# Two kernel stages joined into one program per engine, with the next stage's first loads issued inside the last one

## The chip, the core and the metric

The kernel runs on one core of one Trainium2 chip. The metric is the device time of one execution in microseconds; the number to forecast is the median over several executions. The engines that matter here are TensorE (PE, with PEld its weight loads), VectorE (DVE), ScalarE (ACT), GpSimd (POOL) and SyncE (SP), whose program here issues nearly every DMA.

## What is computed

The reference is one transformer layer on x of shape (4, 1024, 256): linear attention with 16 heads of 64, a layer norm, then a block of latent attention (16 heads of 16, causal softmax) and a mixture of experts, and a last layer norm. The change touches only the middle:

```python
kv_lat = xn @ W_kvd
q_lat = xn @ W_qd
k = (kv_lat @ W_ku).reshape(B, S, NH, HH)
q = (q_lat @ W_qu).reshape(B, S, NH, HH)
v = (kv_lat @ W_vu).reshape(B, S, NH, HD)
q_rope = rope(q_lat @ W_ropeq); k_rope = rope(xn @ W_ropek)
scores = einsum('bqhd,bkhd->bhqk', [q, q_rope], [k, k_rope]) * scale, causal
probs = softmax(scores); y = einsum('bhqk,bkhd->bqhd', probs, v)
```

(The lines on rope and on the scores are drawn together here.)

## The kernel before

The program is five functions in a row, each of which opens a block with one program per engine. At the end of a block every engine waits for all the others, so nothing of the next function starts before the last one is finished, its DMAs included.

**`latent_projections`** (block at L578) goes through the four batches of 1024 tokens. For a batch, PE turns the normalised rows (L800), projects them (L810, L826) into a ring of four PSUM tiles, ACT and DVE cut keys, rotated keys, queries and rotated queries (K, KR, Q, QR) each into three bf16 parts (high on ACT L683, middle on DVE L757 and L760, low on POOL L657), and SP stores them to HBM: three DMAs for each of the four (L609) and one DMA for the values (L616), so 13 stores a batch. SP issues in the order of its program: K, KR, the next batch's input, values, Q, QR. A store is issued when POOL has made its low part. At the end SP waits until all stores have landed (L626, L627).

**`softmax_attention`** (block at L914) works on 16 head groups: four groups of four heads for each batch. One group needs seven loads (L936, L938), issued by `load(b, g)` on SP: for the queries and for the keys a tile of 96 rows, written by three DMAs of 48, 32 and 16 rows of 8 KB each, the first with an outer dimension of three, the second of two (three or two copies or parts of 16 rows); and one DMA for the values. A 97th to 99th row of the keys' tile holds ones, written by POOL (L1000); the same rows of the queries' tile hold the negated row maxima in three parts, so that one matmul gives score minus maximum.

The order within a group is written out by hand. A first pass of 24 units finds the maxima: PE multiplies (L1129, and L1132 for the causal mask), DVE reduces (L1042). POOL negates and splits the maxima (L1008 to L1017), PE turns them (L1149), ACT copies them out (L1076), and SP sends them to the 97th to 99th rows by three small DMAs (`store_maxima`, L943 to L946). The second pass of 12 steps multiplies again (L1183, L1186), ACT takes the exponent (L1095), and PE forms the weighted sum of values (L1169). Units of the next groups are woven into the steps of the running one. At the start there is nothing to weave into, so PE and DVE do all 24 units of group 0 and 12 of group 1 first; then PE waits for the three small DMAs of group 0 (L1178) and the steps begin. SP's program is: loads of groups 0, 1 and 2; `store_maxima` of group 0; then for each group the load of the group three ahead, two stores of results (L952) and `store_maxima` of the next group.

After that follow the output projection with the router, and the experts.

Of the kernel before, what the change touches and what calls it, by code (L numbers as in the profile page):

```python
# [8 lines left out]

# [13 lines left out]
P = 128  # L23
B, S, D = 4, 1024, 256
# [505 lines left out]
def latent_projections(nc, x1, w_ln1, W_kvd, W_qd, W_ku, W_qu, W_vu, W_ropeq, W_ropek, rope, qp, kp, v_dram):  # L530
# [11 lines left out]
    with ExitStack() as ctx:  # L542
        def sb(name, shape, dt=F32):
            return ctx.enter_context(nc.sbuf_tensor("lp_" + name, shape, dt))

        def sem(name):
            return ctx.enter_context(nc.semaphore("lp_" + name))

        ident = sb("ident2", [P, P])
        stage = sb("stage", [P, 3, P])  # L550
        stage_r = sb("stage_r", [P, DC, P])
        w_lat = sb("w_lat", [P, DC, P])
        w_rk = sb("w_rk", [P, DC, P])
        w_up = sb("w_up", [P, 3, P])
        w_v = sb("w_v", [P, D])
        ln1 = sb("ln1", [P, DC])
        cos, sin = sb("cos", [P, S]), sb("sin", [P, S])
        xin, xn = sb("xin", [P, ST, D]), sb("xn", [P, ST, D])
        ssq, rms, rn = sb("ssq", [P, ST]), sb("rms", [P, ST]), sb("rn", [P, ST])
        inv_d, half, eps = sb("inv_d", [P, ST]), sb("half", [P, ST]), sb("eps2", [P, ST])  # L560
        xT = sb("xnT", [P, DC, S])
        lat = sb("lat", [P, S])
        rot, t1, t2 = sb("rot", [P, 2, S]), sb("t1", [P, S]), sb("t2", [P, S])
        r1 = sb("r1", [P, 4, S])
        part = sb("part", [P, 4, 3, S], BF16)
        vs = sb("vs", [P, ST, MH, VW])
        ring = [ctx.enter_context(nc.psum_tensor(f"lp_ps{i}", [P, S], F32)) for i in range(4)]

        w_in, x_in = sem("w2_in"), sem("x1_in")
        part_out = [sem(f"part_out{j}") for j in range(4)]  # L570
        v_out, turn = sem("v_out"), sem("turn")
        const_ready, w_ready = sem("const2_ready"), sem("w2_ready")
        pe_done, act_rel, dve_rel = sem("pe_done"), sem("act_rel"), sem("dve_rel")
        h_ready, r1_ready, m_ready, l_ready = sem("hi_ready"), sem("r1_ready"), sem("mid_ready"), sem("lo_ready")
        rope_step, rot_ready = sem("rope_step"), sem("rot_ready")
        sq_ready, rms_step, rn_step, xn_ready = sem("sq_ready"), sem("rms_step"), sem("rn_step"), sem("xn_ready")

        block = ctx.enter_context(nc.Block())  # L578

        @block.sync  # L580
        def _(sp):
            sp.dma_start(xin[:], x1[0].rearrange("(s t) d -> t s d", t=P)).then_inc(x_in, DMA)
            sp.dma_start(ln1[:], w_ln1.rearrange("(c p) -> p c", p=P), allow_slow_non_contiguous=True).then_inc(w_in, DMA)
            sp.dma_start(w_lat[:, :, 0:LAT], W_kvd.rearrange("(c p) l -> p c l", p=P)).then_inc(w_in, DMA)
            sp.dma_start(w_lat[:, :, LAT:P], W_qd.rearrange("(c p) l -> p c l", p=P)).then_inc(w_in, DMA)
            sp.dma_start(stage_r[:], W_ropek.rearrange("(c p) n -> p c n", p=P)).then_inc(w_in, DMA)
            for i, (rows, w) in enumerate(((slice(0, LAT), W_ku), (slice(LAT, P), W_qu), (slice(LAT, P), W_ropeq))):
                sp.dma_start(stage[rows, i, :], w).then_inc(w_in, DMA)
            sp.wait_ge(const_ready, 1)
            sp.dma_start(w_v[0:LAT, :], W_vu).then_inc(w_in, DMA)  # L590
            for i, table in enumerate((cos, sin)):
                sp.dma_start(table[:], rope[i].unsqueeze(1).broadcast_to([ROPE_W, MH, S])).then_inc(w_in, DMA)
            for j in range(4):
                sp.sem_inc(part_out[j], 1)
            sp.sem_inc(v_out, 1)

            def load_x(b):

                sp.wait_ge(xn_ready, b * ST)
                sp.sem_inc(turn, 1)  # L600
                sp.dma_start(xin[:], x1[b].rearrange("(s t) d -> t s d", t=P)).then_inc(x_in, DMA)

            def batch(b, last):
                def store(j):
                    dst = (kp, kp, qp, qp)[j]
                    rows = slice(P * (j % 2), P * (j % 2) + P)
                    sp.wait_ge(l_ready, b * 4 + (j + 1))
                    for i in range(3):
                        sp.dma_start(dst[b, i, rows, :], part[:, j, i, :]).then_inc(part_out[j], DMA)  # L609

                store(K)
                store(KR)
                if not last:
                    load_x(b + 2)
                sp.wait_ge(act_rel, b * 5 + 5)
                sp.dma_start(v_dram[b].rearrange("(s t) d -> t s d", t=P), vs[:].rearrange("p s h m -> p s (h m)")).then_inc(v_out, DMA)  # L616
                store(Q)
                store(QR)

            load_x(1)  # L620
            with sp.Fori(0, B - 2) as b:
                batch(b, False)
            batch(B - 2, True)
            batch(B - 1, True)
            for j in range(4):
                sp.wait_ge(part_out[j], B * PARTS + 1)  # L626
            sp.wait_ge(v_out, B * DMA + 1)  # L627

        @block.gpsimd
        def _(pool):  # L630
            pool.memset(w_v[:], 0.0).then_inc(const_ready, 1)
            pool.memset(w_up[:], 0.0).then_inc(const_ready, 1)
            pool.memset(ident[:], 0.0).then_inc(const_ready, 1)
            pool.memset(inv_d[:], 1.0 / D).then_inc(const_ready, 1)
            pool.memset(half[:], 0.5).then_inc(const_ready, 1)
            pool.memset(eps[:], RMS_EPS).then_inc(const_ready, 1)
            pool.memset(vs[:], 0.0).then_inc(const_ready, 1)
            pool.wait_ge(const_ready, 7)
            pool.memset(vs[:, :, :, MHD], 1.0).then_inc(const_ready, 1)
            pool.affine_select(out=ident[:], in_=ident[:], compare_op=ALU.not_equal, fill=1.0, base=0,  # L640
                               pattern=[[-1, P]], channel_multiplier=1).then_inc(const_ready, 1)

            def norm(b):

                pool.wait_ge(sq_ready, b * ST + ST)
                pool.tensor_tensor(rms[:], ssq[:], inv_d[:], ALU.mult).then_inc(rms_step, 1)
                pool.wait_ge(rms_step, b * 3 + 1)
                pool.tensor_tensor(rms[:], rms[:], half[:], ALU.pow).then_inc(rms_step, 1)
                pool.wait_ge(rms_step, b * 3 + 2)
                pool.tensor_tensor(rms[:], rms[:], eps[:], ALU.add).then_inc(rms_step, 1)  # L650

            def batch(b, last):
                for j in range(4):
                    if j == 0 and not last:
                        norm(b + 1)
                    pool.wait_ge(m_ready, b * 4 + (j + 1))
                    pool.tensor_tensor(part[:, j, 2, :], r1[:, j, :], part[:, j, 1, :], ALU.subtract).then_inc(l_ready, 1)  # L657

            norm(0)
            with pool.Fori(0, B - 1) as b:  # L660
                batch(b, False)
            batch(B - 1, True)

        @block.scalar
        def _(act):
            def squares(b):
                act.wait_ge(x_in, b * DMA + DMA)
                for s in range(ST):
                    nc.scalar.activation(xn[:, s, :], xin[:, s, :], ACT.Square, accum_out=ssq[:, s:s + 1]).then_inc(sq_ready, 1)

            def transposed(b):
                for i in range(2):
                    act.wait_ge(pe_done, b * PEN + (i + 1))
                    nc.scalar.copy(xT[:, :, i * HALF:(i + 1) * HALF],
                                   ring[(TR0 + i) % 3][:].rearrange("p (c t) -> p c t", c=DC)).then_inc(act_rel, 1)

            squares(0)
            transposed(0)
            act.wait_ge(const_ready, 9)

            def high(b, j, src):
                act.wait_ge(part_out[j], b * PARTS + 1)
                nc.scalar.copy(part[:, j, 0, :], src).then_inc(h_ready, 1)  # L683

            def batch(b, last):
                act.wait_ge(pe_done, b * PEN + (PE0 + LATENT + 1))
                nc.scalar.copy(lat[:], ring[3][:]).then_inc(act_rel, 1)
                if not last:
                    act.wait_ge(rms_step, b * 3 + 3)
                    squares(b + 1)  # L690
# [1297 lines left out]
```

## Time and profile before

| what | us |
|---|---|
| median of 3 runs | 1749.18 (1745.73 to 1749.61) |
| the profiled execution | 1750.52, of which its span (first to last instruction) is 1748.8 |
| PE busy, share of the span | 1495.9 (86%) |
| DVE busy | 1013.9 (58%) |
| ACT busy | 744.0 (43%) |
| POOL busy | 336.1 (19%) |

Times of instructions are microseconds from the start of the span. Busy shares are averages over five unlike functions: the first ends at about 563 us, the latent projections run to about 704 us, the softmax attention to about 1280 us. What a change at the border of two functions is worth is read at that border: what each engine did last, what it waited for, and which wait ended last.

### The profile page before, as it was taken

To read this page: it belongs to the slowest core of one execution; us is meant where nothing else is said; L and a number is where in the kernel's file an instruction comes from. 1 tells how busy PE (TensorE), PEld (TensorE's weight loads), DVE (VectorE), ACT (ScalarE), POOL (GpSimd) and SP (SyncE) were. 2 spreads that over 40 slices of the span, in tenths; PEclk is the share of its full clock that TensorE was granted. 3 is DMA by queue.
4 is the path that set the end of the run, shared out by engine and by line. 5 is a ranking of instruction groups with operands and counts; after the bars stand their busy time and mean duration, and the time that the engine had idled before them with its cause. 6 is when DMAs were issued, how large, how long until landed. Compare 5 with 4: busy or idle time off the path is not lost. (4 is left out here: it accounts for less than half of the span.)

```text
span 1748.8 us, 27506 instructions
## 1 busy us (share of the span) xinstructions
PE 1495.9 (86%) x8921; PEld 996.0 (57%) x8921; DVE 1013.9 (58%) x1799; ACT 744.0 (43%) x1770; POOL 336.1 (19%) x402
## 2 busy tenths in 40 slices
PE   6999999999996585299999999995968858999993
PEld 5677777777765342134444434442326747888882
DVE  6546445455442478286767757763505555657876
ACT  3512421421410343026676656663754423455643
POOL 3100100100101244300000000000005647504336
PEclk9999999999988788569999999997988969999997
DMA  4000100100101375542343433464025503535424
GB/s 135 25 25 1 48 24 0 48 24 0 49 1 50 94 251 213 127 100 63 82 92 73 100 74 74 94 217 112 16 81 185 182 23 121 172 104 158 151 89 137
DMA packets 119410, 157.95 MB, mean 90 GB/s; under 512 B 14336, under 2 KB 92544, under 8 KB 116224
## 3 DMA queue, kind: packets, MB, share of 16 engines
q1 hardware_dynamic: 113152, 139.67, 27.7%
q0 software_dynamic: 6144, 16.79, 3.1%
q8 instruction: 68, 1.11, 0.3%
q14 instruction: 46, 0.38, 0.1%
HBM read 89.97 MB, written 66.06 MB: 89 GB/s over the span
## 5 line engine op out<-in xcount | busy, mean ns | idle before, releaser
L1042 DVE TENSOR_REDUCE sm_mx<-sm_psMax 128x2 f32<-128x1024 f32 (+3 forms) x384 | 354.1, 954 | 200.3 <-PE sm_psMax L1132 115.9
L1095 ACT ACTIVATE sm_pt<-sm_psS 128x512 f32<-128x512 f32 (+3 forms) x768 | 327.9, 494 | 190.9 <-PE sm_psS L1186 149.4
L1129 PE MATMUL sm_psMax<-sm_ks,sm_qs 96*128 96x512 bf16 (+3 forms) x768 | 218.2, 348 | 49.5 <-DMA sm_vp<-v_rows 44.0
L1183 PE MATMUL sm_psS<-sm_qs,sm_ks 99*128 99x512 bf16 (+3 forms) x768 | 216.0, 334 | 28.2 <-DMA sm_qs<-sm_mt 21.2
L1183 PEld LDWEIGHTS sm_psS<-sm_qs,sm_ks 99*128 99x128 bf16 x768 | 69.4, 98 | 200.6 <-ACT sm_pt L1095 131.8
L1169 PE MATMUL psO<-sm_pt,sm_vp 128*32 128x512 f32 (+3 forms) x1536 | 163.9, 499 | 3.0 <-ACT sm_yb L1081 2.1
L1129 PEld LDWEIGHTS sm_psMax<-sm_ks,sm_qs 96*128 96x128 bf16 x768 | 73.4, 102 | 107.6 <-issue 50.3
L513 PE MATMUL psX<-kx,qf 128*128 128x256 f32 x512 | 116.4, 390 | 0.0
L461 PE MATMUL psX<-xs,kf 128*128 128x257 f32 x512 | 115.9, 380 | 0.0
L513 PEld LDWEIGHTS psX<-kx,qf 128*128 128x128 f32 x512 | 100.2, 196 | 15.1
L1132 PE MATMUL sm_psMax<-sm_mask,sm_ident 128*128 128x128 bf16 x512 | 108.1, 230 | 0.0
L1186 PE MATMUL sm_psS<-sm_mask_t,sm_ident 128*128 128x128 bf16 x512 | 105.6, 223 | 0.0
L461 PEld LDWEIGHTS psX<-xs,kf 128*128 128x128 f32 x512 | 96.5, 190 | 13.9
L1008 POOL TENSOR_TENSOR sm_neg<-sm_zero,sm_mx 128x32 f32<-128x32 f32 x16 | 4.3, 267 | 511.9 <-DVE sm_mx L1047 511.9
L235 ACT ACTIVATE ke<-psQ,bq_c 128x512 f32<-128x512 f32 x64 | 44.1, 690 | 116.2 <-PE psQ L400 111.9
L1747 ACT ACTIVATE ex_silu<-ex_psG 128x256 f32<-128x256 f32 x108 | 41.5, 384 | 121.5 <-PE ex_psG L1899 121.5
L1790 DVE TENSOR_TENSOR ex_hidden<-ex_silu,ex_psG 128x256 f32<-128x256 f32 x108 | 44.6, 413 | 78.6 <-ACT ex_silu L1747 78.6
L218 ACT ACTIVATE ke<-ku,neg 128x512 f32<-128x512 f32 x64 | 45.9, 723 | 101.3 <-DVE ku L317 101.3
L1709 POOL DMA_INDIRECT ex_y_back<-y_slots,slot_of x64 | 62.1, 970 | 139.3 <-DMA y_slots<-ex_y_rows 121.1
L1897 PE MATMUL ex_psG<-gate_up_hi,ex_xT_hi 128*128 (+1 forms) x216 | 86.3, 400 | 0.5 <-DVE ex_xT_lo L1783 0.5
L1898 PE MATMUL ex_psG<-gate_up_lo,ex_xT_hi 128*128 (+1 forms) x216 | 86.2, 399 | 0.0
L1899 PE MATMUL ex_psG<-gate_up_hi,ex_xT_lo 128*128 (+1 forms) x216 | 85.9, 397 | 0.0
(254 smaller groups left out, 2847.5 us busy)
## 6 DMA issues: line engine op xcount, KB each, us to landing
x_slots<-sm_clear SPq DMA_DIRECT2D x2, 4864.0 KB, 21.5
ex_xg<-x_slots SPq DMA_DIRECT2D x76, 128.0 KB, 2.1
y_slots<-ex_y_rows SPq DMA_DIRECT2D x76, 128.0 KB, 1.7
v_rows<-lp_vs SPq DMA_DIRECT2D x4, 2048.0 KB, 9.5
sm_vp<-v_rows SPq DMA_DIRECT2D x16, 512.0 KB
y_cols<-sm_yb SPq DMA_DIRECT2D x32, 256.0 KB, 2.3
rt_yT<-y_cols SPq DMA_DIRECT2D x8, 1024.0 KB, 6.7
k_parts<-lp_part SPq DMA_DIRECT2D x24, 256.0 KB, 2.4
```

What stands on the lines that cost most here:

```text
L461: last = pe.matmul(psX[i % 2][:, 0:XW], kf[:, t, s * P:(s + 1) * P], xs[:, t, :], start=t == 0, stop=t == ST - 1)
L513: last = pe.matmul(psX[i % 2][:, 0:D], qf[:, p, t * P:(t + 1) * P], mm[:, p, :], start=p == 0, stop=p == PAIRS - 1)
L1042: dve.tensor_reduce(mx[par][:, part, i, 2 * jj:2 * jj + 2], psA[u % 2][:, :, 0:w], AX.X, ALU.max).then_inc(max_used, 1)
L1095: nc.scalar.activation(pt[k % 3][:, j, 0:n], psB[(k * GH + j) % 3][:, 0:n], ACT.Exp).then_inc(e_ready, 1)
L1129: last = pe.matmul(psA[u % 2][:, a, 0:w], q[0:QK_ROWS, j, i * P:(i + 1) * P], kk[0:QK_ROWS, j, part * HALF:part * HALF + w], start=True, s ...
L1132: last = pe.matmul(psA[u % 2][:, a, w - P:w], ident[:], mask[:], start=False, stop=True)
L1169: last = pe.matmul(psO[VW * j:VW * (j + 1), q0 - HALF * qh:HALF], vp[g % NG][:, i, VW * j:VW * (j + 1)], pt[k % 3][:, j, 0:n], start=i == ...
L1183: done = pe.matmul(psB[(k * GH + j) % 3][:, 0:n], ks[g][:, j, i * P:(i + 1) * P], qs[g][:, j, q0:q0 + n], start=True, stop=not diagonal)
L1186: done = pe.matmul(psB[(k * GH + j) % 3][:, 0:P], ident[:], mask_t[:], start=False, stop=True)
L1897: pe.matmul(psG[n % 2][:], xT_hi[:, n % 2, c, :], hi, start=c == 0, stop=False)
L1898: pe.matmul(psG[n % 2][:], xT_hi[:, n % 2, c, :], lo, start=False, stop=False)
L1899: last = pe.matmul(psG[n % 2][:], xT_lo[:, n % 2, c, :], hi, start=False, stop=c == DC - 1)
```

## The change

`latent_projections` and `softmax_attention` no longer open blocks of their own. Each returns one function per engine, and a new function `latent_and_softmax` opens a single block in which every engine runs its part of the first and then its part of the second. Beyond that:

- SP issues the loads of groups 0, 1 and 2 (all of batch 0) between the stores of the third batch and those of the fourth (`early(sp)`, which is `load_first`). Ahead of them it sends the rows of ones by four DMAs from a small tile. It first waits for constants and for stores that were made long before.
- POOL makes the softmax constants early (`prepare`, after the first norm). The four memsets of the keys' rows of ones are gone; one memset of 3 x 1024 takes their place.
- The barrier between the two stages is replaced by waits of PE and ACT on counters of the first stage, because the PSUM ring and the tile `pt` are shared: `r1`, `t1` and `t2` of the first stage lie in `pt`, and the PSUM tiles of the second lie on those of the first, in another order.
- SP's waits for all stores of the first stage stay where they were, at the end of its first part, and so stand ahead of `store_maxima` of group 0.

```diff
+    def sync(sp, early):
         ...
+        load_x(1)
+        with sp.Fori(0, B - 2) as b:
+            batch(b, False)
+        for j in range(4):
+            sp.wait_ge(part_out[j], PARTS + 1)
+        sp.wait_ge(v_out, DMA + 1)
+        batch(B - 2, True)
+        early(sp)
+        batch(B - 1, True)
+        for j in range(4):
+            sp.wait_ge(part_out[j], B * PARTS + 1)
+        sp.wait_ge(v_out, B * DMA + 1)
...
+        norm(0)
+        early(pool)
+        with pool.Fori(0, B - 1) as b:
+            batch(b, False)
...
+    def load_first(sp):
+        sp.wait_ge(const_ready, 8)
+        for i in range(NG):
+            sp.dma_start(ks[i][QK_ROWS:ROWS], ones[:].unsqueeze(1).broadcast_to([ROWS - QK_ROWS, GH, S])).then_inc(ones_ready, DMA)
+        for g in range(3):
+            load(sp, 0, g)
...
+    def sync(sp):
         ...
+        store_maxima(0, -1)
+
+        def group(b, g, last):
...
-            for i in range(NG):
-                pool.memset(ks[i][QK_ROWS:ROWS], 1.0).then_inc(ones_ready, 1)
-                pool.wait_ge(ones_ready, i + 1)
...
+        pool.memset(ones[:], 1.0).then_inc(const_ready, 1)
...
+    def scalar(act):
+        act.wait_ge(latent.l_ready, 4 * B)
+        act.sem_inc(e_ready, 3)
...
+    def tensor(pe):
+        pe.sem_inc(pv_done, 3)
+        pe.wait_ge(const_ready, 7)
+        pe.wait_ge(latent.act_rel, 5 * B)
...
+        pe.wait_ge(ones_ready, NG * DMA)
+        pe.wait_ge(latent.dve_rel, 4 * B + 1)
...
+        @block.sync
+        def _(sp):
+            latent.sync(sp, softmax.load_first)
+            softmax.sync(sp)
```

The other engines' parts are joined in the same way; the instructions of the loops are the same as before.

## Rows read from the trace of the kernel before

**Rows 1.** PE's timeline around the border (start, length, then idle time and releaser).
```profile
683.30 3.70 PE L810 MATMUL lp_ps<-lp_lat,lp_w_up 128*128 128x512 f32 x8 [0.47 <-DVE lp_r L757]
730.98 0.27 PE L1129 MATMUL sm_psMax<-sm_ks,sm_qs 96*128 96x128 bf16 x1 [43.98 <-DMA sm_vp<-v_rows]
...
768.39 0.63 PE L1183 MATMUL sm_psS<-sm_qs,sm_ks 99*128 99x512 bf16 x1
```

**Rows 2.** Stage table: us, busy PE, PEld, DVE, ACT, POOL, clock, DMA share, GB/s.
```profile
690.00:705.00 15.00, 0.00 (x0) 0.00 (x0) 7.11 (x7) 1.04 (x1) 4.66 (x5) 0.50 0.82 298
705.00:731.00 26.00, 0.02 (x1) 0.05 (x2) 0.00 (x0) 0.00 (x0) 15.22 (x10) 0.50 0.70 132
731.00:769.00 38.00, 32.33 (x128) 12.59 (x129) 31.58 (x37) 0.26 (x1) 1.26 (x5) 0.50 0.37 90
```

**Rows 3.** Timelines of DVE, POOL and ACT around the border.
```profile
697.71 0.69 DVE L760 CAST lp_part<-lp_r 128x1024 bf16<-128x1024 f32 x1
...
596.14 0.20 POOL L646 TENSOR_TENSOR lp_rms<-lp_ssq,lp_inv_d 128x8 f32<-128x8 f32 x1 [21.53 <-ACT lp_xn L669]
...
698.48 2.12 POOL L657 TENSOR_TENSOR lp_part<-lp_r,lp_part 128x1024 bf16<-128x1024 f32 x1 [5.89 <-DVE lp_part L760]
...
706.40 14.20 POOL L1000 MEMSET sm_ks<- 3x4096 bf16 x4
...
761.55 0.26 ACT L1076 CAST sm_mt<-sm_psMax 96x128 bf16<-96x128 f32 x1 [65.13 <-PE sm_psMax L1149]
```

**Rows 4.** SP's timeline of DMA issues (start, length of the issuing, how many).
```profile
677.03 1.30 SPq L609 DMA_DIRECT2D q_parts<-lp_part  x3
...
687.12 4.05 SPq L609 DMA_DIRECT2D k_parts<-lp_part  x6
...
704.72 2.06 SPq L936 DMA_DIRECT2D sm_qs<-q_parts  x3
...
708.86 14.48 SPq L936 DMA_DIRECT2D sm_qs<-q_parts  x3
...
725.24 16.60 SPq L936 DMA_DIRECT2D sm_qs<-q_parts  x3
...
743.27 0.42 SPq L938 DMA_DIRECT2D sm_vp<-v_rows  x1
761.84 1.88 SPq L946 DMA_DIRECT2D sm_qs<-sm_mt  x3
...
837.51 2.30 SPq L936 DMA_DIRECT2D sm_qs<-q_parts  x3
...
846.74 8.91 SPq L952 DMA_DIRECT2D y_cols<-sm_yb  x1
...
1185.08 14.42 SPq L952 DMA_DIRECT2D y_cols<-sm_yb  x1
```

**Rows 5.** Stage table, columns as in rows 2: the traffic of stores, then of loads.
```profile
688.00:704.00 16.00, 0.00 (x0) 0.00 (x0) 9.08 (x8) 1.04 (x1) 6.09 (x3) 0.56 0.89 327
...
708.00:716.00 8.00, 0.00 (x0) 0.00 (x0) 0.00 (x0) 0.00 (x0) 7.88 (x3) 0.50 1.03 169
716.00:724.00 8.00, 0.00 (x0) 0.00 (x0) 0.00 (x0) 0.00 (x0) 4.54 (x2) 0.50 0.28 74
...
750.00:756.00 6.00, 5.44 (x19) 1.50 (x18) 5.62 (x6) 0.00 (x0) 0.00 (x0) 0.50 0.19 67
756.00:760.00 4.00, 3.39 (x21) 1.97 (x20) 3.08 (x6) 0.00 (x0) 1.26 (x5) 0.50 0.13 50
760.00:764.00 4.00, 3.27 (x14) 1.32 (x12) 2.60 (x3) 0.26 (x1) 0.00 (x0) 0.50 0.09 30
```

**Rows 6.** DMA view: packets of 688 to 704 us; a small DMA's KB and landing.
```profile
DMA packets 2761, 5.23 MB, mean 327 GB/s; under 512 B 208, under 2 KB 208, under 8 KB 2761
...
sm_qs<-sm_mt SPq DMA_DIRECT2D x45, 8.0 KB, 2.3
```

**Rows 7.** Waits from 560 us to 1300 us: us in total, times, longest.
```profile
PE sm_psS L1183 <- DMA sm_qs<-sm_mt: 21.2, 1, 21.2
```

More of the change, by code:

```diff
@@ new lines, in sync, with store_maxima, store_y @@
+    def sync(sp):
+        for i in range(2):
+            sp.sem_inc(y_out[i], 1)
+        def store_maxima(b, g):
+            sp.wait_ge(mt_copied, at(b, g, 1, 2))
+            dst, src = qs[(g + 1) % NG], mt[(g + 1) % 2]
+            for part in range(3):
+                sp.dma_start(dst[QK_ROWS + part:QK_ROWS + part + 1].rearrange("p h (i t) -> p (h i) t", t=P),
+                             src[part * 32:(part + 1) * 32, :]).then_inc(m_in, DMA)
+        def store_y(b, g, qh):
+            sp.wait_ge(y_copied, at(b, g, 2, qh + 1))
+            sp.sem_inc(y_turn, 1)
+            sp.dma_start(y_dram[b, qh, g], yb[qh][:]).then_inc(y_out[qh], DMA)
+        store_maxima(0, -1)
+        def group(b, g, last):
+            if not (last and g == NG - 1):
+                sp.wait_ge(pv_done, at(b, g, SN, 3))
+            if not (last and g > 0):
+                load(sp, b, g + 3)
+            store_y(b, g, 0)
+            if not (last and g == NG - 1):
+                store_maxima(b, g)
+            store_y(b, g, 1)
+        with sp.Fori(0, B - 1) as b:
+            for g in range(NG):
+                group(b, g, False)
+        sp.wait_ge(clear_ready, 1)
+        for rows in slots:
+            n_rows = rows.shape[0] // P
+            sp.dma_start(rows.rearrange("(n p) d -> p n d", p=P),
+                         clear[:].unsqueeze(1).broadcast_to([P, n_rows, D])).then_inc(cleared, DMA)
+        for g in range(NG):
+            group(B - 1, g, True)
+        for i in range(2):
+            sp.wait_ge(y_out[i], B * NG * DMA + 1)
+        sp.wait_ge(cleared, len(slots) * DMA)
@@ new lines, in gpsimd, with negate, done, group @@
+    def gpsimd(pool):
+        def negate(b, g, par):
+            def done(n):
+                return at(b, g, 5, n)
+            pool.wait_ge(mx_ready, at(b, g, 1, 1))
+            pool.tensor_tensor(neg[par][:].rearrange("p (j i) -> p j i", j=GH), zero[:].rearrange("p (j i) -> p j i", j=GH),
+                               mx[par][:, 0].rearrange("p i j -> p j i"), ALU.subtract).then_inc(neg_step, 1)
+            pool.wait_ge(neg_step, done(1))
+            pool.tensor_tensor(nb[par][:, HI], neg[par][:], zero[:], ALU.add).then_inc(neg_step, 1)
+            pool.wait_ge(neg_step, done(2))
+            pool.tensor_tensor(rem[par][:], neg[par][:], nb[par][:, HI], ALU.subtract).then_inc(neg_step, 1)
+            pool.wait_ge(neg_step, done(3))
+            pool.tensor_tensor(nb[par][:, MID], rem[par][:], zero[:], ALU.add).then_inc(neg_step, 1)
+            pool.wait_ge(neg_step, done(4))
+            pool.tensor_tensor(nb[par][:, LO], rem[par][:], nb[par][:, MID], ALU.subtract).then_inc(neg_step, 1)
+        negate(0, 0, 0)
+        def group(b, g, last):
+            if not (last and g == NG - 1):
+                negate(b, g + 1, (g + 1) % 2)
+        with pool.Fori(0, B - 1) as b:
+            for g in range(NG):
+                group(b, g, False)
+        for g in range(NG):
+            group(B - 1, g, True)
@@ new lines, in vector, with unit, group @@
+    def vector(dve):
+        dve.sem_inc(max_used, 2)
+        def unit(b, g, u):
+            g, par = g, g % 2
+            i, jj, part = Y_UNITS[u]
+            if u == 0 and not (isinstance(b, int) and b == 0 and g < 2):
+                dve.wait_ge(neg_step, at(b, g - 2, 5, 1))
+            w = P * (i + 1) - HALF * part if part == i // 4 else HALF
+            dve.wait_ge(max_ready, at(b, g, UN, u + 1))
+            dve.tensor_reduce(mx[par][:, part, i, 2 * jj:2 * jj + 2], psA[u % 2][:, :, 0:w],
+                              AX.X, ALU.max).then_inc(max_used, 1)
+            if u == UN - 1:
+                dve.wait_ge(max_used, at(b, g, UN, UN + 2))
+                dve.tensor_tensor(mx[par][:, 0, 4:ST], mx[par][:, 0, 4:ST], mx[par][:, 1, 4:ST],
+                                  ALU.max).then_inc(mx_ready, 1)
+        for u in range(UN):
+            unit(0, 0, u)
+        for u in range(UN // 2):
+            unit(0, 1, u)
+        def group(b, g, last):
+            for k in range(SN):
+                ahead, us = (1, (12 + 2 * k, 13 + 2 * k)) if k < 6 else (2, (2 * k - 12, 2 * k - 11))
+                if not (last and g + ahead >= NG):
+                    for u in us:
+                        unit(b, g + ahead, u)
+        with dve.Fori(0, B - 1) as b:
+            for g in range(NG):
+                group(b, g, False)
+        for g in range(NG):
+            group(B - 1, g, True)
@@ new lines, in scalar, with copy_maxima, copy_y, group @@
+    def scalar(act):
+        act.wait_ge(latent.l_ready, 4 * B)
+        act.sem_inc(e_ready, 3)
+        def copy_maxima(b, g):
+            par = (g + 1) % 2
+            act.wait_ge(mt_ready, at(b, g, 1, 2))
+            nc.scalar.copy(mt[par][:], psM[0:QK_ROWS, 0, 0:P]).then_inc(mt_copied, 1)
+        def copy_y(b, g, qh):
+            act.wait_ge(pv_done, at(b, g, SN, (SN if qh else 4) + 3))
+            act.wait_ge(y_out[qh], at(b, g, DMA, 1))
+            nc.scalar.copy(yb[qh][:], psO[:]).then_inc(y_copied, 1)
+        copy_maxima(0, -1)
+        def group(b, g, first, last):
+            for k, (qh, i) in enumerate(Y_STEPS):
+                q0 = max(HALF * qh, P * i)
+                n = HALF * (qh + 1) - q0
+                if k == 9 and not (last and g == NG - 1):
+                    copy_maxima(b, g)
+                for j in range(GH):
+                    act.wait_ge(s_ready, at(b, g, EN, k * GH + j + 1))
+                    if j == 0:
+                        act.wait_ge(pv_done, at(b, g, SN, k + 1))
+                    nc.scalar.activation(pt[:, k % 3, j, 0:n], psB[(k * GH + j) % 3][:, 0:n], ACT.Exp).then_inc(e_ready, 1)
+                    if j == 1 and k == 1 and not (first and g == 0):
+                        copy_y(b, g - 1, 1)
+                    if j == 1 and k == 5:
+                        copy_y(b, g, 0)
+        for g in range(NG):
+            group(0, g, True, False)
+        with act.Fori(1, B - 1) as b:
+            for g in range(NG):
+                group(b, g, False, False)
+        for g in range(NG):
+            group(B - 1, g, False, True)
+        copy_y(B - 1, NG - 1, 1)
@@ L954, in _ @@
-            for g in range(3):
-                load(0, g)
-            store_maxima(0, -1)
-            def group(b, g, last):
-                if not (last and g == NG - 1):
-                    sp.wait_ge(pv_done, at(b, g, SN, 3))
-                if not (last and g > 0):
-                    load(b, g + 3)
-                store_y(b, g, 0)
-                if not (last and g == NG - 1):
-                    store_maxima(b, g)
-                store_y(b, g, 1)
-            with sp.Fori(0, B - 1) as b:
-                for g in range(NG):
-                    group(b, g, False)
@@ L1019, in _ @@
-            negate(0, 0, 0)
-            def group(b, g, last):
-                if not (last and g == NG - 1):
-                    negate(b, g + 1, (g + 1) % 2)
-            with pool.Fori(0, B - 1) as b:
-                for g in range(NG):
-                    group(b, g, False)
-            for g in range(NG):
-                group(B - 1, g, True)
+            latent.gpsimd(pool, softmax.prepare)
+            softmax.gpsimd(pool)
+        @block.scalar
+        def _(act):
+            latent.scalar(act)
+            softmax.scalar(act)
@@ L1050, in _ @@
-            for u in range(UN):
-                unit(0, 0, u)
-            for u in range(UN // 2):
-                unit(0, 1, u)
-            def group(b, g, last):
-                for k in range(SN):
-                    ahead, us = (1, (12 + 2 * k, 13 + 2 * k)) if k < 6 else (2, (2 * k - 12, 2 * k - 11))
-                    if not (last and g + ahead >= NG):
-                        for u in us:
-                            unit(b, g + ahead, u)
-            with dve.Fori(0, B - 1) as b:
-                for g in range(NG):
-                    group(b, g, False)
@@ L1197, in _ @@
-            for g in range(NG):
-                group(0, g, True, False)
-            with pe.Fori(1, B - 1) as b:
-                for g in range(NG):
-                    group(b, g, False, False)
-            for g in range(NG):
-                group(B - 1, g, False, True)
-            weighted_sum(B - 1, NG - 1, SN - 1)
+            latent.tensor(pe)
+            softmax.tensor(pe)
 NBLK = B * NH
```

883 lines of the change are left out of this document (399 added, 484 removed).

## The prediction

> **What bounds the kernel now.** The page gives PE 86% of the span, but that is a mean over five stages, so I read the border that the change touches. First the stage table [rows 2]: from 690 to 731 us PE does nothing, for 26 us of that DVE and ACT do nothing either, and the granted clock stands at 0.50, the lower of the two levels. From 731 to 769 us, with DVE busy for 31.58 of 38 us, PE is back, still at 0.50. Then PE's timeline [rows 1]: its last projection ends at 687.0, the first unit of the maxima starts at 730.98, 43.98 us later, released by the load of the values, and the first matmul of the second pass starts at 768.39. So 81 us lie between the two kinds of full work. Then the other engines [rows 3]: DVE's last work of the old stage ends at 698.4, POOL's at 700.6. Last SP's timeline [rows 4]: the loads of group 0 start at 704.72, after the last store has landed and the block has changed. The chain is thus: last split on DVE and POOL, last store landed, first load issued at 704.72, landed 26.3 us later, first pass of 37.4 us, second pass. The change works on its third link.
>
> **The change part by part.** *Constants.* The four memsets of ones (14.20 us on POOL) lay beside the 26.3 us of the load, and nothing waited for them before 768: removing them gains nothing. The early constants, the memsets and selects that take some 2 us ahead of 706.40 and one memset of a quarter of 3.55 us, fall into POOL's idle 21.53 us [rows 3]. Cost nothing; if that cover were gone, 3 us. The four DMAs of ones cost SP's issuing: 1.88 us for three of the like [rows 4], so 2.5 us, all of it ahead of the loads.
>
> *Loads moved ahead.* The third batch's last store is issued by 677.03 + 1.30 = 678.3 [rows 4]. With the DMAs of ones the first load starts at 680.8 where it was 704.72: 23.9 us earlier. The DMA engines are then as empty as they were at 704.72. Bounds for the landing: not before DVE is free at 698.4 would it be of use, and not after the old 730.98. I take the old time to landing, 26.3 us, since both loads start on an empty queue and have the second group's load behind them: 707.1. PE (687.0), DVE (698.4) and POOL (700.6) are free by then, so the first pass runs from 707.1 to 744.5, still at DVE's pace.
>
> *Stores moved behind.* SP issues in order, and the fourth batch's 13 stores now stand behind 21 loads. Nothing of the fourth batch's computing waits for them, since its buffers wait for the third batch's stores, which are ahead of the loads. But SP itself does: it waits for all of them to land, and behind that wait is queued `store_maxima` of group 0, for which PE waits. So I need the time at which the stores land.
>
> Issuing 21 loads took from 704.72 to 743.69, because SP is held at the start of the second and third load (14.48 and 16.60 us for three issues that take 2.06 at first) [rows 4]. The third load thus begins to move at about 725.24 + 16.60 - 2.06 = 739.8. A store right behind a load is held too: the one at 846.74 is through at 855.65, 18.1 us after that load's first issue. Shifted by 23.9 us, the third load begins at 716, and the first of the 13 stores gets through at 734, where it was 687.12. The load itself is not over then. A load has a phase in which all DMA engines are busy (share 1.03, 169 GB/s) and one in which few are (share 0.28, then 0.19 and 0.13 at the end, so two to four of 16) [rows 5]. The last traffic of the third load fades between 760 and 764; I take 762, which becomes 738.1. The 13 stores were 5.23 MB [rows 6] and filled 0.89 of 16 us [rows 5], 14.2 us with every DMA engine full. They are shared out over all the engines, also those that still work on the load, so they are done at 738.1 + 14.2 = 752.3 rather than at 734 + 14.2 = 748.2; I take the later, as the row of the held store shows that stores don't pass a load. With 1.7 us to land (the small DMA's 2.3 us less its issuing), SP goes on at 754.
>
> The fewness of busy DMA engines has a rule to it. The measured 57 us for the three loads, where this estimate gives 69, decides for my sum.
>
> *The wait that takes over.* ACT copies the maxima at 761.81 now, 30.8 us after the first unit [rows 1, 3], so at 737.9 in the new order; the three small DMAs would be ready to go then, but SP comes at 754. Three issues take 1.88 us and the last one lands 2.3 us after its start [rows 4, 6], so 3.6 us in all: 757.6. PE, done with its 36 units at 744.5, waits 13 us and starts the second pass at 757.6 instead of 768.39: **10.8 us earlier**. A wait of this very kind is in the trace already: once PE waits 21.2 us for these small DMAs [rows 7], where SP is held by other traffic. Everything behind keeps its distances: the load of group 3 follows `store_maxima` as before, and the later stages are not touched. What is late next is then nothing at this border but SP's queue.
>
> **Sum.** The profiled execution took 1750.52 us; less 10.8 is 1739.7. It stands 1.3 us over the median of the runs (1749.18), so I predict **1738.4**. Bounds of the unknowns: stores flowing from 734 give SP free at 750, second pass at 753.5, 14.9 us gained, 1734.3. The third load ending at 764 (740.1 shifted) and 16 us for the stores, gaps included, give 757.8, then 761.4, 7.0 us gained, 1742.2. The likeliest case alone is 1734 to 1743.
>
> **The rivals.** *Hidden stores.* If the stores land by 741, SP is in time for the maxima, the second pass starts at 744.5, and the whole head start of 23.9 us stays: 1725.3. For it: in the thin phases 12 to 14 of 16 DMA engines are free [rows 5]. Against it: SP's order, and the store at 846.74 that was held behind a load though most engines were idle. Chance 0.17.
>
> *Given back.* The few busy DMA engines take longer than I count, or the stores slow the load's tail: SP goes on between 760 and 765, and the gain is small or nothing, 1748 in the middle. (The estimate by the Trainium skill's rule, above, ends here.) To this belongs that the change doesn't do what it says, a first load held until the old time, with the same result. Against it: the DMA queue is empty at 680 as at 704. Chance 0.13.
>
> *Slower.* SP is held once more among the 13 stores, at the value store or the first Q store, as the y store at 1185.08 was for 14.42 us [rows 4]. SP would go on at 768.4 and the second pass start at 772, 3.6 us later than now: 1752.8. It decides from SP being free later than 764.8 (768.39 less 3.6). Against it: before, 13 stores in a row were issued without such a stop, and only loads hold SP. Chance 0.08.
>
> **How the numbers follow.** Forecast 0.62, hidden stores 0.17, given back 0.13, slower 0.08. A measurement of this kernel can tell 0.2% from no change, 3.5 us, so faster means below 1745.7: the forecast's whole range and the first rival, with a little of the second, 0.80; same 0.12; slower 0.08. The range takes in the forecast's own and the hidden stores: 1724 to 1744.
>
> **What would show it.** Right: SP's first load at about 681, PE's first unit at about 707 released by a load, the fourth batch's K store held until about 734, SP's wait for the last store ending at about 754, and PE waiting some 13 us for the small DMAs ahead of L1183's counterpart at about 757.6. Wrong in the second step: a first unit after 712, or one that waits for DVE. Wrong in the third: small DMAs sent right after ACT's copy (hidden stores), or later than 765 (slower). The distances behind the start of the second pass should be as before; if they change, the sum is missing a term.

## The result and the profile after

| | us |
|---|---|
| before, 8 runs | 1748.47 (1745.73 to 1749.61) |
| after, 8 runs | 1742.01 (1739.03 to 1745.69) |
| ratio | 0.9956, 95% interval 0.9944 to 0.9967 |
| profiled execution after | 1741.4, span 1739.7 |

The change gains 6.5 us by the medians, 6 to 10 by the interval. The forecast was 1738.4, in a range of 1724 to 1744.

The page of the kernel after, span and busy times: nothing is computed less, only POOL lost its 14.20 us of memsets.
```profile
span 1739.7 us, 27499 instructions
PE 1494.4 (86%) x8921; PEld 996.4 (57%) x8921; DVE 1014.1 (58%) x1799; ACT 743.8 (43%) x1770; POOL 321.9 (19%) x399
```

PE's timeline of the kernel after, at the border (start, length, instruction, then idle time and its releaser); it answers to [rows 1]. The first unit comes 25 us earlier than before; the second pass, 14.4 us earlier, now stands behind a wait for the small DMAs of the maxima.
```profile
681.47 3.70 PE L814 MATMUL lp_ps<-lp_lat,lp_w_up 128*128 128x512 f32 x8 [0.47 <-DVE pt L762]
...
705.78 0.27 PE L1137 MATMUL sm_psMax<-sm_ks,sm_qs 96*128 96x128 bf16 x1 [20.60 <-DMA sm_vp<-v_rows]
...
754.01 0.58 PE L1192 MATMUL sm_psS<-sm_qs,sm_ks 99*128 99x512 bf16 x1 [10.62 <-DMA sm_qs<-sm_mt]
```

SP's timeline of DMA issues after (start, length, how many), which answers to [rows 4]: the four DMAs of ones, three loads of which the second and third are held, the fourth batch's keys, its values and queries, and only then the maxima. The line of 13.66 us is the first of the six key stores by itself: it is through at 731.67. The last line is SP's wait for the stores (total us, times, longest), from the view of waits.
```profile
676.73 3.19 SPq L927 DMA_DIRECT2D sm_ks<-sm_ones  x4
679.96 2.14 SPq L946 DMA_DIRECT2D sm_qs<-q_parts  x3
...
684.00 14.42 SPq L946 DMA_DIRECT2D sm_qs<-q_parts  x3
...
700.32 15.79 SPq L946 DMA_DIRECT2D sm_qs<-q_parts  x3
...
718.01 16.75 SPq L612 DMA_DIRECT2D k_parts<-lp_part  x6
...
718.01 13.66 SPq L612 DMA_DIRECT2D k_parts<-lp_part  x1
...
734.80 0.78 SPq L619 DMA_DIRECT2D v_rows<-lp_vs  x1
735.62 9.16 SPq L612 DMA_DIRECT2D q_parts<-lp_part  x6
750.63 1.87 SPq L960 DMA_DIRECT2D sm_qs<-sm_mt  x3
...
SPq L633 <- DMA q_parts<-lp_part: 5.5, 1, 5.5
```

ACT's timeline after, the copy of the maxima, answers to [rows 3]. They are ready for SP at 736.6; SP sends them at 750.63.
```profile
736.35 0.26 ACT L1084 CAST sm_mt<-sm_psMax 96x128 bf16<-96x128 f32 x1 [41.76 <-PE sm_psMax L1157]
```

The stage table after (us, busy PE, PEld, DVE, ACT, POOL, clock, DMA share, GB/s). Up to 731.5 us SP still holds the first store, so what moves is the third load, at the end on few DMA engines. Then the stores fill all of them until 746 us, a tail of 4 us on few engines follows, and by 750 us nothing is left.
```profile
726.00:731.50 5.50, 4.65 (x16) 1.25 (x14) 5.29 (x5) 0.00 (x0) 0.00 (x0) 0.50 0.16 63
731.50:734.00 2.50, 2.18 (x13) 1.31 (x14) 1.97 (x6) 0.00 (x0) 1.25 (x5) 0.50 0.71 269
734.00:746.00 12.00, 7.60 (x29) 2.77 (x27) 7.70 (x9) 0.26 (x1) 0.00 (x0) 0.50 1.03 383
746.00:750.00 4.00, 0.00 (x0) 0.00 (x0) 0.00 (x0) 0.00 (x0) 0.00 (x0) 0.50 0.15 58
750.00:754.00 4.00, 0.00 (x0) 0.02 (x1) 0.00 (x0) 0.00 (x0) 0.00 (x0) 0.50 0.03 6
```

To see where the gain went (groups counted from 0 to 15) I cut PE's timeline at the same five instructions in each of four traces: the two above and a second one of each kernel (the experiments "before again" and "after again"). Lengths in us; "to the second pass" is from the end of PE's last projection to the start of the second pass.

| | PE's last projection ends at | to the second pass | from there to group 12 | group 12 to 13 | to the router | router to end |
|---|---|---|---|---|---|---|
| before | 687.0 | 81.4 | 385.2 | 52.7 | 97.6 | 445.0 |
| before again | 685.5 | 81.9 | 384.7 | 52.6 | 97.9 | 445.2 |
| after | 685.2 | 68.8 | 385.8 | 56.4 | 97.1 | 446.4 |
| after again | 686.1 | 68.4 | 386.1 | 57.0 | 99.4 | 447.3 |
| means, after less before | -0.6 | -13.0 | +1.0 | +4.0 | +0.5 | +1.8 |

The row of differences adds up to -6.3 us, where the medians give -6.5. So the border gave 13.0 us, 2.2 more than forecast, and later stages took 7.3 back. The largest piece lies between the groups 12 and 13. In PE's timeline (columns as above) the two starts after are these, with a longer wait than in [rows 7]:
```profile
1139.81 0.39 PE L1192 MATMUL sm_psS<-sm_qs,sm_ks 99*128 99x512 bf16 x1
...
1196.23 0.61 PE L1192 MATMUL sm_psS<-sm_qs,sm_ks 99*128 99x512 bf16 x1 [24.92 <-DMA sm_qs<-sm_mt]
```

There SP sends two large stores of zeros (`clear`, which empties the experts' slots), then a load, a result and the maxima, all through one queue. First SP's timeline and the stage table of the kernel before:
```profile
1158.61 9.92 SPq L974 DMA_DIRECT2D x_slots<-sm_clear  x2
1168.58 14.51 SPq L936 DMA_DIRECT2D sm_qs<-q_parts  x3
...
1199.54 2.21 SPq L946 DMA_DIRECT2D sm_qs<-sm_mt  x3
...
1160.61:1180.61 20.00, 19.84 (x158) 8.21 (x157) 14.25 (x17) 13.86 (x31) 1.26 (x5) 1.00 1.09 386
```
and then the same views of the kernel after:
```profile
1144.85 10.77 SPq L986 DMA_DIRECT2D x_slots<-sm_clear  x2
1155.67 17.01 SPq L946 DMA_DIRECT2D sm_qs<-q_parts  x3
...
1190.33 1.84 SPq L960 DMA_DIRECT2D sm_qs<-sm_mt  x3
...
1146.85:1166.85 20.00, 19.84 (x158) 8.22 (x157) 14.25 (x17) 13.86 (x31) 1.26 (x5) 1.00 1.04 347
```
In the same 20 us, from 2 us behind the first issue on and with the engines doing the same work, the zeros run at 347 GB/s instead of 386, and the maxima are sent 45.5 us after the clearing begins instead of 40.9.

### The profile page after: what moved, and what is told of

Read it like the earlier page. It is cut to its first block and busy times, and to the rows that moved or that the text cites. A ratio compares the mean times of both kernels' runs of the same rounds, so it can differ in the third digit from the quotient of the medians.

```text
span 1739.7 us, 27499 instructions
## 1 busy us (share of the span) xinstructions
PE 1494.4 (86%) x8921; PEld 996.4 (57%) x8921; DVE 1014.1 (58%) x1799; ACT 743.8 (43%) x1770; POOL 321.9 (19%) x399
## 5 line engine op out<-in xcount | busy, mean ns | idle before, releaser
L1103 ACT ACTIVATE pt<-sm_psS 128x512 f32<-128x512 f32 (+3 forms) x768 | 328.1, 494 | 205.0 <-PE sm_psS L1195 163.7
L1178 PE MATMUL sm_psO<-pt,sm_vp 128*32 128x512 f32 (+3 forms) x1536 | 164.2, 500 | 3.2 <-ACT sm_yb L1089 2.3
```

The source lines that it names most:

```text
L1103: nc.scalar.activation(pt[:, k % 3, j, 0:n], psB[(k * GH + j) % 3][:, 0:n], ACT.Exp).then_inc(e_ready, 1)
L1178: last = pe.matmul(psO[VW * j:VW * (j + 1), q0 - HALF * qh:HALF], vp[g % NG][:, i, VW * j:VW * (j + 1)], pt[:, k % 3, j, 0:n], start=i == ...
```

## The experiments

Two things were to be settled: what sets the gain at the border, and what took 4 us at the clearing. On the border my theory was that of the prediction: SP stands in its wait for the stores, and these come late because a load keeps few DMA engines busy for long. Rivals: the DMA queue and not SP's order delays the maxima; the joined block alone brings the gain. On the clearing: it is **chance**, different from execution to execution, or it is **layout**: in the joined block the softmax tiles lie behind those of the first stage, which are still in use, and so all have other addresses than before. In the program as built the tile of zeros starts at byte 123904 of each partition before, a multiple of 256, and at 217824 after, 224 bytes behind one.

**After again.** The kernel after, unaltered, beside the kernels that follow.

> The changed kernel once more, unaltered. In the first profile the second pass started 14.4 us earlier than before, but the clearing of x_slots ran at 348 GB/s where it was 387, PE waited 24.9 us for the small DMAs behind it where it had waited 21.2, and the end came only 9.1 us earlier. Theory 'chance': the rate of the clearing changes from one execution to the next; here it may be 387 again, PE waits about 21 us, and the span is about 4 us shorter. Theory 'layout': with the changed placing of the tile of zeros the rate stays near 348 and PE's wait near 25 us. Time by both 1738 to 1744.

Measured: 1742.88 us against 1752.05 for the kernel before on that chip, ratio 0.995 [0.9937, 0.9963]. The zeros go at 347 GB/s again and PE's wait is 25.4 us (21.2 before). Chance becomes unlikely, and the border is the same to half a microsecond (table above).

**Wait moved.** SP's waits for the last stores go behind the maxima of group 0:

```diff
         early(sp)
         batch(B - 1, True)
+
+    def landed(sp):
         for j in range(4):
             sp.wait_ge(part_out[j], B * PARTS + 1)
...
         store_maxima(0, -1)
+        latent.landed(sp)
```

> The changed kernel, with SP's wait for the fourth batch's stores put behind the three small DMAs of group 0 instead of ahead of them. Main theory (SP's order holds the second pass up): SP is free when its last store is issued, at about 744.8, so the small DMAs go 5.5 us earlier, at about 745, and the second pass starts at 748 to 750 instead of 754: 4 to 6 us faster than the changed kernel. Rival (the small DMAs are held by traffic on the DMA engines, whoever issues them when): they land behind the stores all the same, at 753 or later, and the time stays within 1.5 us of the changed kernel.

Measured: 1739.45 us, ratio 0.9929 [0.9916, 0.9942], 3.4 us below the kernel after. SP's and PE's timelines of this kernel:
```profile
737.81 9.26 SPq L612 DMA_DIRECT2D q_parts<-lp_part  x6
747.27 3.25 SPq L962 DMA_DIRECT2D sm_qs<-sm_mt  x3
...
753.48 0.59 PE L1195 MATMUL sm_psS<-sm_qs,sm_ks 99*128 99x512 bf16 x1 [7.85 <-DMA sm_qs<-sm_mt]
```
SP sends the maxima right behind the last store, but they now travel behind the stores' data: from the first issue to the second pass it is 6.2 us instead of 3.4 (750.63 to 754.01 in the kernel after). Counted from the end of the last projection (687.05 here, 685.17 in the kernel after), SP sends them after 60.2 us instead of 65.5, 5.2 sooner; 2.8 of that goes into the longer transfer, and 2.4 are left: the second pass starts 66.4 us behind the projection instead of 68.8. Each theory has a share: the wait held SP, and without it the stores' traffic takes half of that back.

**Loads last.** The joined block is kept, and the loads go behind the fourth batch's stores, as before the change:

```diff
         batch(B - 2, True)
-        early(sp)
         batch(B - 1, True)
+        early(sp)
```

> The joined program alone: the first loads are issued behind the fourth batch's stores, so that only the block border is gone. Main theory (the moved loads carry the gain): SP comes to the loads at about 703 after four DMAs of ones (3.2 us), first unit at about 729, second pass at about 766 to 767 where it was 768.4: within 2 us of the kernel before. Rival (the missing border carries the gain): the second pass starts by 760 and most of the 6 us remain.

Measured: 1757.32 us, ratio 1.0032 [1.002, 1.0045]: slower than before. PE's timeline of this kernel puts the first unit where [rows 1] had it:
```profile
729.92 0.26 PE L1137 MATMUL sm_psMax<-sm_ks,sm_qs 96*128 96x128 bf16 x1 [44.60 <-DMA sm_vp<-v_rows]
```
From the last projection to the second pass it takes 82.0 us, as before the change. So the joined block by itself, with its early constants, brings nothing at the border, and the whole 13 us are the loads' new place. The 5.3 us more than before, where at most 2 were expected, are what the change costs elsewhere: groups 12 to 13 take 56.8 us here too, 4.1 more than before, and the router to the end 446.9, 1.8 more.

**Spread loads.** Each load's DMAs with an outer dimension of three or two become DMAs of 16 rows each, so a load has 13 DMAs instead of 7, with the same bytes:

```diff
-    LOAD = 7 * DMA
+    LOAD = 13 * DMA
...
-        for dst, src, same in ((qs[g], qp, True), (ks[g], kp, False)):
-            for lo, n, part in ((0, 3, HI), (48, 2, MID if same else HI), (80, 1, LO if same else HI)):
-                sp.dma_start(dst[lo:lo + 16 * n].rearrange("p h t -> p (h t)"),
-                             rows(src, part, n, same)).then_inc(load_in[g], DMA)
+        for dst, src, parts in ((qs[g], qp, (HI, HI, HI, MID, MID, LO)), (ks[g], kp, (HI, MID, LO, HI, MID, HI))):
+            for n, part in enumerate(parts):
+                f = src[b, part].rearrange("(d h) t -> d h t", h=MH)[:, GH * g:GH * g + GH, :]
+                sp.dma_start(dst[16 * n:16 * n + 16].rearrange("p h t -> p (h t)"),
+                             f.rearrange("d h t -> d (h t)")).then_inc(load_in[g], DMA)
```

> The changed kernel, with each load's two DMAs of 48 rows and two of 32 rows cut into DMAs of 16 rows, 13 for a load instead of 7, same bytes. Main theory (the first loads and the stores behind them are late because a load's large DMAs run on two or three DMA engines): a load takes 12 to 14 us instead of 25.8, the first pass starts when DVE is free, at about 697, the stores have landed by about 735, and the second pass starts at 735 to 738 instead of 754; the wait behind the clearing is also shorter by 5 to 10 us; 18 to 28 us faster than the changed kernel. Rival (the loads are bound by the rate of HBM at about 170 GB/s, or by SP's issuing): the first unit stays within 4 us of 705.8, and the time within 3 us of the changed kernel, or later for the 6 more issues of a load.

Measured: 1721.94 us, ratio 0.9829 [0.9813, 0.9845], 20.9 us below the kernel after. PE's and SP's timelines and the stage table of this kernel:
```profile
697.04 0.26 PE L1129 MATMUL sm_psMax<-sm_ks,sm_qs 96*128 96x128 bf16 x1 [10.89 <-DVEq L1033]
...
738.28 0.58 PE L1184 MATMUL sm_psS<-sm_qs,sm_ks 99*128 99x512 bf16 x1 [3.63 <-DMA sm_qs<-sm_mt]
...
703.36 11.00 SPq L612 DMA_DIRECT2D k_parts<-lp_part  x6
...
734.90 1.88 SPq L952 DMA_DIRECT2D sm_qs<-sm_mt  x3
...
706.00:720.00 14.00, 11.79 (x41) 3.67 (x40) 12.54 (x14) 0.00 (x0) 0.00 (x0) 0.50 1.07 167
720.00:734.00 14.00, 11.38 (x47) 4.48 (x45) 11.48 (x15) 0.26 (x1) 1.26 (x5) 0.50 1.00 380
```
against the first of these stretches in the kernel after:
```profile
706.00:720.00 14.00, 12.03 (x52) 5.04 (x49) 11.34 (x14) 0.00 (x0) 0.00 (x0) 0.50 0.38 95
```
The first unit is now released by DVE's part of the program: the load is there before DVE is. With all DMA engines at work (share 1.07 instead of 0.38) the same loads and stores are over some 15 us sooner: the stores, at 380 GB/s from 720 to 734 us, have no tail on few engines, so that the tail in the kernel after is the loads' doing. SP is free sooner, and PE's wait for the maxima falls from 10.62 to 3.63 us. The second pass starts 52.1 us after the last projection, 16 us sooner than in the kernel after; the rest of the gain comes from the later groups, whose loads were cut in the same way (groups 12 to 13 take 50.6 us instead of 57.0). The few DMA engines of a load, which the prediction had named, thus cost the border 16 us.
**Two loads ahead.** Only groups 0 and 1 are fetched early; group 2 comes behind the maxima, and the wait for the stores behind that:

```diff
-        for g in range(3):
+        for g in range(2):
             load(sp, 0, g)
...
         store_maxima(0, -1)
+        load(sp, 0, 2)
+        latent.landed(sp)
```

> The changed kernel with only groups 0 and 1 fetched ahead of the fourth batch's stores; group 2 is fetched behind the small DMAs of group 0, and the wait for the stores comes behind that. Main theory (each load in front of the stores delays them by about 18 us): the stores are through SP by about 727 instead of 745 and have landed by about 733, the small DMAs go when ACT has the maxima, at about 737 to 738, and the second pass starts when PE's first pass is over, at about 743 to 745; group 2's load lands at about 762 to 765, where PE wants it at about 762; 6 to 11 us faster than the changed kernel. Rival (group 2's load then comes too late and PE waits for it as long as it did for the stores): the second pass starts at 744 but stops for 8 us or more at the first unit of group 2, and the time stays within 2 us.

Measured: 1740.05 us against 1752.46 before, ratio 0.9922 [0.9908, 0.9937]. PE's timeline of this kernel:
```profile
768.60 0.23 PE L1141 MATMUL sm_psMax<-sm_ks,sm_qs 96*128 96x128 bf16 x1 [3.94 <-DMA sm_vp<-v_rows]
```
The second pass starts 58.4 us after the last projection, 10 us sooner than in the kernel after, and without a wait. But the units of group 2, which are woven into the steps of group 0, now wait for their load, and from the second pass to group 12 it takes 390.9 us instead of 386.1: half of the gain is lost again, 3.94 us of it in this wait. By the medians it is 2.8 us below the kernel after, which ran on another chip. The outcome lies between the theories: order alone frees the border, and the time that the load needs on its few engines shows up one group later.

**Aligned.** In the kernel after, one unused tile of 32 bytes ahead of the softmax tiles puts the tile of zeros on a multiple of 256 again:

```diff
+    sb("pad", [P, 8])
     qs = [sb(f"qs{i}", [ROWS, GH, S], BF16) for i in range(NG)]
```

> The changed kernel with one tile of 32 bytes added ahead of all softmax tiles, so that each of them lies 32 bytes higher, the tile of zeros at a multiple of 256 bytes as in the kernel before instead of 224 bytes behind one. Theory 'layout' (the clearing of x_slots reads the tile of zeros from an unaligned place, and this is what gives 4 us back): the clearing runs at 387 GB/s again instead of 348, its two issues take 9.9 us instead of 10.75, PE's wait behind it falls from 25 to 21 us, and the kernel is 3 to 5 us faster than the changed one. Rival 'order' (the clearing is slower for another reason, say the HBM or SBUF place itself or the program's length): it stays at 348 GB/s, and the time within 1.5 us of the changed kernel.

Measured: 1738.29 us, ratio 0.9918 [0.9904, 0.9932], 4.6 us below the kernel after by the medians. The two ran on different chips, on which the kernel before took 1752.46 us and 1752.05. SP's timeline and the stage table of this kernel at the clearing:
```profile
1144.90 9.95 SPq L987 DMA_DIRECT2D x_slots<-sm_clear  x2
...
1186.39 1.83 SPq L961 DMA_DIRECT2D sm_qs<-sm_mt  x3
...
1146.90:1166.90 20.00, 19.84 (x158) 8.21 (x157) 14.25 (x17) 13.86 (x31) 1.26 (x5) 1.00 1.09 386
```
The zeros run at 386 GB/s, the maxima go out 41.5 us after the clearing begins, and group 12 to 13 takes 52.4 us as in the kernel before.

**Before again, shifted by 224, shifted by 128.** The other direction, on the kernel before: once unaltered, then with an unused tile of 224 bytes ahead of `clear`, then with one of 128 bytes (`[P, 32]`).

```diff
         zero = sb("zero", [P, GH * ST])
+        sb("pad", [P, 56])
         clear = sb("clear", [P, D])
```

> The kernel before once more, for a second profile. Theory 'layout': the clearing runs at 387 GB/s and PE waits 21 us behind it as in the first profile; theory 'chance': the rate differs from the first profile by some per cent. From the start of the router's stage to the end the first profile had 445 us (1303.8 to 1748.8), and those of the changed kernel had 446 to 448: if it is chance, this one lies in between too.

> The kernel before, with 224 bytes of padding ahead of the tile of zeros and nothing else, so that this tile lies 224 bytes behind a multiple of 256, as in the changed kernel. Theory 'layout': the clearing's two issues take 10.75 us instead of 9.9, it runs at about 348 GB/s instead of 387, PE waits 25 us instead of 21 behind it, and the kernel is 3 to 5 us slower than before, though no work is joined or moved. Rival (the slower clearing belongs to the joined program in some other way, and the 32 bytes of the earlier run helped something else): 9.9 us, 387 GB/s, 21 us, same time within 1.5 us.

> The same with 128 bytes of padding: the tile lies 128 bytes behind a multiple of 256, but at a multiple of 64. If what matters is the multiple of 64 bytes: 387 GB/s and 9.9 us. If it is the multiple of 256: a lower rate, between 348 and 387 GB/s or near 348, and up to 4 us more.

Measured: unaltered 1749.51 us (one execution) with 386 GB/s, as in the first trace. Shifted by 224: 1755.85 us against 1750.79, ratio 1.0026 [1.0016, 1.0036], the zeros at 347 GB/s and PE's wait 25.0 us. Shifted by 128 (one execution, 1757.51 us), SP's timeline and the stage table:
```profile
1156.78 10.71 SPq L975 DMA_DIRECT2D x_slots<-sm_clear  x2
...
1158.78:1178.78 20.00, 19.83 (x158) 8.21 (x157) 14.25 (x17) 13.86 (x31) 1.27 (x5) 1.00 1.04 347
```
Layout stands in both directions: two kernels that differ only in where the tile of zeros and the small tiles behind it lie differ by 5 us in their medians, some 4 of them in PE's wait at the clearing. A multiple of 128 doesn't do; of the places measured only the multiple of 256 is quick. The Trainium skill, page "DMA: Bandwidth & Descriptors", section "How a descriptor splits into AXI transactions", has the rule for it: a transaction starts at a multiple of 256 bytes, and a descriptor that doesn't pays for the bytes ahead of it. For a row of 1 KB, estimates from that page are 32 beats when aligned, 36 at an offset of 128 and 39 at 224, so 343 and 317 GB/s from the 386 measured. The run at 128 agrees (347); the one at 224 doesn't (347 too), so there the measurement decides.

**Spread, wait moved and aligned together.** The edits of those three runs in one kernel.

> The three cures together: loads in DMAs of 16 rows, SP's wait for the stores behind the small DMAs, and the softmax tiles 32 bytes higher. Spread loads alone gave 1721.9. If the gains are separate: second pass at about 735 rather than 738.3, since the first pass from 697 lasts 37.4 us and SP is free at about 727 when ACT has the maxima, and 2 to 4 us at the clearing: 1715 to 1719. If the spread loads have already taken what the other two give: 1720 to 1723.

Measured: 1715.1 us, ratio 0.9793 [0.9777, 0.9808], 27.8 us below the kernel after (on another chip) and 37.4 below the one before. PE's timeline and its longest waits for the maxima (total us, times, longest):
```profile
736.42 0.59 PE L1188 MATMUL sm_psS<-sm_qs,sm_ks 99*128 99x512 bf16 x1 [0.74 <-DMA sm_qs<-sm_mt]
...
PE sm_psS L1188 <- DMA sm_qs<-sm_mt: 16.6, 2, 15.8
```
The gains of the three add up nearly (20.9, 3.4 and 4.6 make 28.9); that they do fits the different places in which they lie: the loads' length, SP's order, and the clearing. What is left at the border is 0.74 us; the clearing still makes PE wait 15.8 us.

## Why the prediction held in part

**Constants and rows of ones.** POOL lost its 14.20 us and nothing gained from that, as forecast: with the loads last, the border takes as long as before. The four DMAs took 3.2 us of SP's issuing where I had 2.5.

**Loads moved ahead.** The stage of the profiled execution after starts some 1.8 us earlier than that of before (last projection ending at 685.17 instead of 687.0), so its instants are to be read with 1.8 us added. The first load then starts at 681.8 (forecast 680.8), and the first unit at 707.6 (707.1), released by the load.

**Stores behind the loads.** The first store got through at 731.7 + 1.8 = 733.5 (forecast 734), held as the row of the held y store said. From there the forecast let the stores run on all the DMA engines, with the end set by those that still had the load to finish. That is what the table shows: 12 us at 383 GB/s, then the tail of 4 us at a share of 0.15, which the spread loads do away with. The last data moved at about 750 + 1.8 = 751.8 (752.3). SP was free at 750.6 + 1.8 = 752.4 instead of 754, mostly because it went on some 0.6 us behind the last data where I had 1.7 for the landing.

**The wait that takes over.** PE waited 10.62 us for the maxima where 13 were forecast; the small DMAs took 3.4 us (3.6). The second pass began at 754.0 + 1.8 = 755.8 instead of 757.6, so this term was too small: 12.6 us in the profile, 13.0 over two traces, against 10.8. Of the 1.8 us in the profile, 1.6 are SP's earlier end and 0.2 the small DMAs.

**Everything behind keeps its distances.** This is the step that failed. The prediction had "the later stages are not touched" and named what would show otherwise. The term missing from the sum is the address of the tile of zeros: moved off a multiple of 256 bytes, the clearing costs PE 4 us more, shown in both directions. Another 3 us are spread over the rest (table above); most of it lies between the router and the end, where the unaltered kernel before takes 445 us and every other kernel here 446.4 to 450.3, aligned or not, shifted versions of the kernel before among them. Its cause stays open; no run was made for it, and only two traces of the unaltered kernel before stand against the rest. The forecast time came out 3.6 us too low because these 7.3 us outweigh the 2.2 more at the border and two small gains: the first stages ended 0.6 us sooner, and the median before is 1748.47 over eight executions where the forecast started from 1749.18. That the time lies within the forecast range is thus in part luck, since two errors offset each other: with 10.8 us at the border and the 7.3 given back it would be 1744.2, just outside.

**The rivals.** Hidden stores did not come about: SP came 14 us after the maxima. The kernels with two loads ahead (no wait) and with spread loads (3.63 us) come near it. "Given back" had the right outcome in part, 6.5 of 13 us, by a mechanism that it didn't have: neither the tail of the load nor a load held until the old time, but a stage 400 us later. "Slower" did not happen: SP was held for 13.66 us at the first of the 13 stores, and no later one took more than 2.99 us to issue.

## What to carry to other kernels

When transfers are moved past others in one queue, sum up how long each keeps the queue and on how many DMA engines it runs: here the new place of the loads brought 13 us at the border, and their shape 16 us more. When a change adds, drops or moves tiles, look at where all the others come to lie, and compare the GB/s of the large transfers, not only the stage that was edited. Cutting a trace at the same few instructions in every kernel shows a gain and what is given back as two numbers, where the medians show only their sum.

## What the hardware showed that was not expected

- Stores of 1 KB rows from SBUF to HBM run at 386 GB/s from a tile at a multiple of 256 bytes and at 347 from one that is 128 or 224 bytes off, with the same instructions.
- Three DMAs of 8 KB let PE go on 3.4 us after the first issue with the queue empty, 6.2 us with stores just ahead of them.
- With the DMA engines full in both cases, a stretch of loads moved 167 GB/s (706 to 720 us with spread loads), the stores 383 GB/s (734 to 746 us after): a full share says nothing of the bytes.
